# Two halves of the first attention's scale, value copies around the second's, and the order of loads and of the split ahead of the product keys

## The edit

`row_scale` gets `parts`; each part works on its own columns, and the VectorE side is cut into a beginning (add epsilon) and a rest. A `table` function runs one square root whose result is not used.

```diff
+def row_scale(nc, ctx, mv, scale, rms, name, parts=1):
...
+    def on_vector_begin(dve, part=0):
+        at = columns(part)
+        dve.tensor_scalar(a[:, at], mv[:, at, 1], LN_EPS, None, ALU.add).then_inc(a_ready, 1)
+
+    def on_vector_rest(dve, part=0):
...
+    def table(act):
+        act.activation(root[:], a[:], ACT.Sqrt)
```

```diff
+            if fresh:
+                scale_act(act, 0)
             if not route:
                 spread_keys()
-            if fresh:
-                scale_act(act)
...
+                if fresh and i == SECOND_SCALE:
+                    scale_act(act, 1)
...
             if fresh:
                 statistics(0, 2)
+                dve.wait_ge(fresh_ready, TILES // 2)
+                scale_begin(dve, 0)
...
             if fresh:
-                statistics(2, 4)
-                dve.wait_ge(fresh_ready, TILES)
-                scale_dve(dve)
+                scale_rest(dve, 0)
...
                 normalise(i + 3, t + (c + 3) // 2, (c + 3) % 2)
+                if fresh and i in (-2, -1):
+                    statistics(i + 4, i + 5)
+                if fresh and i == SECOND_SCALE:
+                    dve.wait_ge(fresh_ready, TILES)
+                    scale_begin(dve, 1)
+                if fresh and i == SECOND_SCALE + 1:
+                    scale_rest(dve, 1)
...
+SECOND_SCALE = 11
```

```diff
             if not fresh:
-                scale_dve(dve)
-            if route:
-                normalise(0, 0, 0)
-                route.begin(dve, mv, scale)
+                scale_begin(dve)
             dve.memset(vals[:, :, :, DK:DK + 1], 1.0)
             dve.memset(pr[:, :, :, UW:UC * P], 0.0)
             for b in range(B):
+                if route and b == B // 2:
+                    scale_rest(dve)
+                    normalise(0, 0, 0)
...
+            if route:
+                route.begin(dve, mv, scale)
```

```diff
-            sp.dma_start(up[:], up_d).then_inc(up_loaded, 16)
...
             load(1)
+            sp.dma_start(up[:], up_d).then_inc(up_loaded, 16)
             load(2)
...
             step(PAIRS - 2, 0, turns=False)
+            sqrt_table(act)
...
             norm(0)
+            split(0, 0)
             norm(1)
-            split(0, 0)
```

More of the change, by code:

```diff
@@ L36 @@
 E8, CAP = 8, N // 8
-def row_scale(nc, ctx, mv, scale, rms, name):
-    var = mv[:, :, 1]
+def row_scale(nc, ctx, mv, scale, rms, name, parts=1):
     a = ctx.enter_context(nc.sbuf_tensor(name + "_a", [P, TILES], F32))
@@ L53, in row_scale, with columns, settle @@
     rounds = 2 if rms else 1
+    width = TILES // parts
+    n = [0]
+    def columns(part):
+        return slice(part * width, (part + 1) * width)
+    def on_vector_begin(dve, part=0):
+        at = columns(part)
+        dve.tensor_scalar(a[:, at], mv[:, at, 1], LN_EPS, None, ALU.add).then_inc(a_ready, 1)
+    def on_vector_rest(dve, part=0):
+        at = columns(part)
+        var = mv[:, at, 1]
+        def settle(ins):
+            ins.then_inc(step, 1)
+            n[0] += 1
+            dve.wait_ge(step, n[0])
+        for k in range(rounds):
+            if k > 0:
+                settle(dve.tensor_tensor(t[:, at], scale[:, at], scale[:, at], ALU.mult))
+                settle(dve.tensor_tensor(t[:, at], t[:, at], var, ALU.mult))
+                dve.tensor_scalar(a[:, at], t[:, at], RMS_EPS, None, ALU.add).then_inc(a_ready, 1)
+            dve.wait_ge(root_ready, part * rounds + k + 1)
+            settle(dve.reciprocal(r[:, at], root[:, at]))
+            settle(dve.tensor_tensor(t[:, at], r[:, at], r[:, at], ALU.mult))
+            dve.wait_ge(a_ready, part * rounds + k + 1)
+            settle(dve.tensor_tensor(t[:, at], t[:, at], a[:, at], ALU.mult))
+            settle(dve.tensor_scalar(t[:, at], t[:, at], -0.5, 1.5, ALU.mult, ALU.add))
+            if k == 0:
+                settle(dve.tensor_tensor(scale[:, at], r[:, at], t[:, at], ALU.mult))
+            else:
+                settle(dve.tensor_tensor(r[:, at], r[:, at], t[:, at], ALU.mult))
+                settle(dve.tensor_tensor(scale[:, at], scale[:, at], r[:, at], ALU.mult))
@@ L55, in on_vector, with on_scalar @@
     def on_vector(dve):
-        n = 0
+        on_vector_begin(dve)
+        on_vector_rest(dve)
+    def on_scalar(act, part=0):
+        at = columns(part)
         for k in range(rounds):
[L58 to L98, removed]
+            act.wait_ge(a_ready, part * rounds + k + 1)
+            act.activation(root[:, at], a[:, at], ACT.Sqrt).then_inc(root_ready, 1)
+    def table(act):
+        act.activation(root[:], a[:], ACT.Sqrt)
+    if parts > 1 or not rms:
+        return on_vector_begin, on_vector_rest, on_scalar, table
@@ L101, in attention @@
+    return on_vector, on_scalar, table
 def attention(nc, tag, x_in, x_out, mv, ctxT, wqT, wkT, wvT, woT, bmask, ident_d, rope=None, mask=None,
@@ L198, in attention @@
             "av_ready", "sum_inv", "o_ready", "out_ready", "res_done", "stats"))
-        scale_dve, scale_act = row_scale(nc, ctx, mv, scale, False, tag + "_ln")
+        scale_begin, scale_rest, scale_act, sqrt_table = row_scale(nc, ctx, mv, scale, False, tag + "_ln", 2 if fresh else 1)
         NCONST = 4 + (4 if rope else 1) + (1 if mask is not None else 0) + (2 if route else 0)
@@ L983, in product_key_experts @@
         out_ready, summed, stats = sem("out_ready"), sem("summed"), sem("stats")
-        scale_dve, scale_act = row_scale(nc, ctx, mv, scale, True, "pe_ln")
+        scale_dve, scale_act, sqrt_table = row_scale(nc, ctx, mv, scale, True, "pe_ln")
         STEPS = 13
```

## The program it belongs to

```python
x = x + xattn0(_layernorm(x), ctx)            # 16 heads of 16, 77 context rows
x = x + product_keys(_layernorm(x))           # rmsnorm, 8 heads, top 8 of 64 x 64 experts
x = x + xattn1(_layernorm(x), ctx, mask)      # the same with rotary positions and a mask
x = x + routed(_layernorm(x))                 # 8 experts, each takes at most 512 tokens

def _layernorm(x, eps=1e-05):
    m = mean(x); v = var(x)
    return (x - m) / sqrt(v + eps)

def product_keys(x):                          # shortened
    xn = x * rsqrt(mean(x * x) + 1e-6) * norm_w
    q = (xn @ w_q.T).reshape(b, t, 8, 2, 128)
    ...                                       # top 8 of sim1 and of sim2, top 8 of their 64 sums
    hidden = gelu(xn . expert_down[fi]) * relu(fs)
    return sum(hidden * expert_up[fi])
```

## The kernel as it stood

| what | value |
|---|---|
| median of three runs | 1774.57 us (1773.08 to 1776.31) |
| the profiled execution's own time | 1773.8 us |
| span of its trace | 1772.1 us |
| mean granted TensorE clock | 0.959 |
| TensorE (PE) busy | 1630.9 us, 92% |
| VectorE (DVE) busy | 1324.0 us, 75% |
| ScalarE (ACT) busy | 674.8 us, 38% |

### One profiled run, no edit

The page is one execution under the profiler, slowest core; times in us unless marked ns, Lnnn a source line. Parts: engine busy times, 40 slices in busy tenths (PEclk is TensorE's granted clock), DMA queues, the critical chain, the costliest instruction groups (busy, mean ns, idle before and its releaser), DMA issues. The chain is left out here.

```text
span 1772.1 us, 46118 instructions
## 1 busy us (share of the span) xinstructions
PE 1630.9 (92%) x18004; PEld 1372.5 (77%) x18004; DVE 1324.0 (75%) x5007; ACT 674.8 (38%) x1826; POOL 132.9 (7%) x181
## 2 busy tenths in 40 slices
PE   2999995899999999999999999999977799999577
PEld 1899993688888888888888888788866688888445
DVE  5566773888888888888888788788892677787544
ACT  1877993422123113213212212312201577766322
POOL 2000000000000000000000000000000211114334
PEclk7999997999999999999999999999988799999779
DMA  8211113000111011011010000000001213223131
GB/s 267 83 47 57 57 52 140 7 2 17 16 32 26 9 32 32 3 31 32 3 32 27 10 18 26 27 2 13 15 2 50 38 56 102 91 80 94 60 118 59
DMA packets 67383, 82.68 MB, mean 47 GB/s; under 512 B 16316, under 2 KB 59014, under 8 KB 66647
## 3 DMA queue, kind: packets, MB, share of 16 engines
q1 hardware_dynamic: 55286, 58.53, 11.7%
q0 software_dynamic: 7712, 16.88, 3.2%
q10 hardware_dynamic: 4160, 4.19, 0.7%
HBM read 59.32 MB, written 25.30 MB: 48 GB/s over the span
## 5 line engine op out<-in xcount | busy, mean ns | idle before, releaser
L1086 PE MATMUL pe_ps_o<-pe_up,pb_hid 128*128 128x256 f32 x2048 | 449.9, 381 | 1.4 <-DVE pb_hid L1301 1.4
L1086 PEld LDWEIGHTS pe_ps_o<-pe_up,pb_hid 128*128 128x128 f32 x2048 | 388.0, 191 | 53.5 <-DVE pb_hid L1301 1.6
L1063 PE MATMUL pe_ps_h<-pe_x_hi,pb_halves 128*128 128x256 f16 x2048 | 357.5, 274 | 1.1 <-ACT pb_hid L1156 1.1
L1156 ACT ACTIVATE pb_hid<-pe_ps_h,pb_back 128x512 f32<-128x512 f32 x256 | 175.9, 687 | 417.2 <-PE pe_ps_h L1063 417.1
L1063 PE MATMUL pe_ps_h<-pe_x_lo,pb_halves 128*128 128x256 f16 x1024 | 279.6, 273 | 0.0
L501 ACT ACTIVATE a_pr<-a_ps_s,a_mx 128x77 f32<-128x77 f32 x1024 | 240.4, 361 | 22.2 <-DVE a_mx L575 20.7
L1301 DVE TENSOR_TENSOR pb_hid<-pb_hid,pe_ps_w 128x512 f32<-128x512 f32 x256 | 164.5, 684 | 100.0 <-PE pe_ps_w L1076 99.5
L1063 PEld LDWEIGHTS pe_ps_h<-pe_x_hi,pb_halves 128*128 128x128 f16 x2048 | 200.5, 98 | 29.7 <-ACT pb_hid L1156 1.4
L399 PE MATMUL a_ps_v<-a_vals_bd,a_pT 128*128 128x136 f32 x1280 | 190.0, 279 | 0.5 <-ACT a_pT L492 0.5
L575 DVE TENSOR_REDUCE a_mx<-a_ps_s 128x4 f32<-128x308 f32 x256 | 121.8, 476 | 91.8 <-PE a_ps_s L373 91.6
L1076 PEld LDWEIGHTS pe_ps_w<-pe_cols,pe_rows 64*128 64x128 f16 x8192 | 131.8, 97 | 69.3 <-issue 69.3
(11 more groups left out here) (240 smaller groups left out, 2147.9 us busy)
## 6 DMA issues: line engine op xcount, KB each, us to landing
slots_d<-in_blank SPq DMA_DIRECT2D x8, 520.0 KB, 10.2
pb_halves<-in_x ACTq DMA_DIRECT2D x4, 1024.0 KB, 14.8
a_xa<-in_x POOLq DMA_DIRECT2D x32, 128.0 KB, 2.3
a_xr<-in_x SPq DMA_DIRECT2D x32, 128.0 KB, 2.1
pb_hid<-in_down SPq DMA_DIRECT2D x1, 4096.0 KB, 18.4
x<-a_xo SPq DMA_DIRECT2D x32, 128.0 KB, 1.7
pe_x<-x SPq DMA_DIRECT2D x16, 256.0 KB, 10.3
pe_up<-in_up SPq DMA_DIRECT2D x1, 4096.0 KB, 13.9
```

What stands on the lines that cost most here:

```text
L1063: last = pe.matmul(ps_h[:, g % 2, j, :], w_part[:, c, f, :], x_part[:, p, c, :], start=(c == 0 and n == 0), stop=(c == DC - 1 and n == 2))
L1086: last = pe.matmul(ps_o[:, q, :], hid[:, p, f, q * P:(q + 1) * P], up[:, f, :], start=(f == 0), stop=(f == NF - 1))
L1156: act.activation(hid[:, p, 2 * g:2 * g + 2, :], ps_h[:, g % 2], ACT.Gelu, scale=back[:, 0:1]).then_inc(hid_ready, 1)
```

## On the chip

New time over old: 0.9927, so faster.

| what | before | changed |
|---|---|---|
| median | 1774.49 us (four runs, 1773.08 to 1776.31) | 1761.90 us (four runs, 1760.51 to 1762.43) |
| the profiled execution's own time | 1773.8 us | 1762.43 us |
| span of its trace | 1772.1 us | 1760.7 us |
| mean granted TensorE clock | 0.959 | 0.965 |
| TensorE busy | 1630.9 us | 1632.1 us |

The ratio of the runs is 0.9927, with a 95% interval from 0.9911 to 0.9942: 12.6 us or 0.7% faster. The busy times hardly moved, so nothing was made cheaper; waits went away.

The account below looks back on a forecast made before the run. The prediction took the kernel as bound by TensorE nearly everywhere, with gains only at three stage openings where TensorE is empty. It summed 10.2 + 1 + 1.5 = 12.7 us, from 1774.6 to 1762.0 us, range 1758 to 1766.

Parts of the forecast that it names:

- The main cause: Product keys' opening: the largest piece of the gain, 10.2 us in sum.
- 9.2 us for this: Product keys' opening: with the split first, it can start at 297.55 us instead of 306.78.
- a table load taken out of the stage: Product keys' opening: square-root table, 1.28 us, loaded in the idle end of the stage before; about 1.0 us more.
- the 4 MB table now comes later: Product keys: output rows asked for some 4 us later, needed only after the 16 hidden groups, so no cost.
- First attention: First attention: 3 us kept at the opening against 1.5 to 2 us lost in the steady stretch; net 1 us.
- 3 us of the 6 us of statistics: First attention's opening: over 6 us of statistics move into the two filling steps; 3 us of gain kept.
- the second half's square root: First attention's steady stretch: two table loads and an activation, 2.8 us of ScalarE; 1.5 to 2 us lost.
- the missing idle time of the filling steps: First attention: the two filling steps have some idle time for the moved statistics, but not for all.
- a wait for the tokens of the next tiles: First attention's filling: the next tiles' tokens compete with the same large loads as before.
- Second attention: Second attention's opening: TensorE's 3.44 us wait for the first value copies shortens; 1.5 us gained.
- The failed step: Second attention: value copies come earlier, but key projections then wait for constants still landing; 1.5 us counted.

## Review

### Why the prediction was right in its sum and wrong in one step

**The main cause: 10 us in the opening of the product keys, as forecast.** The second stage takes the tokens in pairs of tiles, and TensorE can begin its similarities when VectorE has split the turned tokens of pair 0 into two fp16 parts. The kernel before finished the turned tokens of pair 0 at 297.55 us but could split them only at 306.78, because VectorE first had to normalise pair 1, whose tokens had been asked for behind a 4 MB table. The prediction put the gain at 9.2 us for this, 1.0 us for a table load taken out of the stage, 10.2 us together. Measured between the stage's first work and its first one-hot rows (`pe_rows`, the chosen indices written out as rows with a single one): 52.33 us before and 42.08 in the changed kernel, 10.25 us. With only the two orders of this opening changed (the split ahead of pair 1, pair 1's load ahead of the table), the kernel before went from 1773.56 to 1764.56 us, 9.0 us of the 12.6. Its trace shows 9.4 us at the one-hot rows, so about 0.9 is left for the table load, which no kernel changed by itself: in the changed kernel the stage's first root starts 0.21 us after the stage's first work instead of 1.25. That the 4 MB table now comes later cost nothing: the gain is whole at the first one-hot rows and still whole at the end of the stage (0.63 us more, in the changed kernel's trace).

**Which half did it.** Either half would have brought most of it: with the split order alone the opening is 7.9 us shorter, with the load order alone 6.8. They remove one wait at two places. With the split order alone VectorE still stood 7.70 us for pair 1, only later, ahead of the first winners; with the load order alone the split still stood behind a wait of 4.23 us. The prediction credited the split order with the whole 9.2 us and did not say that the load order is needed for the last 1.5 us.

**First attention: right in both sizes, 1 us forecast, 1.29 measured, but with one cause that it did not name.** The prediction kept 3 us of the 6 us of statistics moved out of the opening: the first attended tile (`a_o`) was ready at 52.77 us instead of 55.71, 2.94 us earlier, and so were the tiles up to 11. It charged 1.5 to 2 us for the second half's square root in the full pipeline: at tile 12 the lead was down to 1.28 us, a loss of 1.66, and stayed so to the last tile (282.51 against 283.80). These are the rows of the tiles 0 and 12, the kernel before and then the changed one:

```profile
55.71 0.42 DVE L744 TENSOR_TENSOR a_o<-a_ps_v,a_rs 128x256 f32<-128x256 f32 x1
...
148.98 0.42 DVE L744 TENSOR_TENSOR a_o<-a_ps_v,a_rs 128x256 f32<-128x256 f32 x1
```

```profile
52.77 0.42 DVE L759 TENSOR_TENSOR a_o<-a_ps_v,a_rs 128x256 f32<-128x256 f32 x1
...
147.70 0.42 DVE L759 TENSOR_TENSOR a_o<-a_ps_v,a_rs 128x256 f32<-128x256 f32 x1
```

The first normalised tile came 5.86 us earlier, so 2.92 us were lost while the pipeline filled. The last quarter of the statistics held VectorE for 3.2 us from 39.77, ScalarE waited for it, and the matmuls at 49.11 us in the kernel before came at 44.52 in the changed one, 4.59 us earlier: 1.3 us lost. Ahead of them TensorE had stood idle for 2.09 us (0.80 before), and behind them it ran for a while at half its clock where the kernel before had the full one; the query at 51.70 came at 48.76, 2.94 us earlier, which is the other 1.65 us. The prediction named the missing idle time of the filling steps and a wait for the tokens of the next tiles. The first is seen; no wait for tokens is, and the kernel before had one of 1.76 us. The lower clock was not in the prediction. No run tested this share by itself. The windows, the kernel before and then the changed one (length, busy PE, PEld, DVE, ACT, POOL, granted clock, DMA share, GB/s):

```profile
50.00:52.00 2.00, 2.00 (x19) 1.88 (x18) 0.98 (x3) 1.97 (x9) 0.00 (x0) 1.00 0.04 14
```

```profile
46.00:48.00 2.00, 2.00 (x10) 1.73 (x9) 0.80 (x2) 1.92 (x9) 0.00 (x0) 0.50 1.08 461
```

Over all kernels measured, the stage behind this attention began between 288.89 and 289.76 us in the four traces with the old first attention and between 286.79 and 287.88 in the four with the new one, so the gain is clear and 1.29 is at its low end.

ScalarE's timeline at the second half's root shows the price, two table loads around 0.22 us of work, back to back:

```profile
137.47 1.28 ACT L93 ACT_TABLE_LOAD   x1
138.76 0.22 ACT L93 ACTIVATE a_ln_root<-a_ln_a 128x16 f32<-128x16 f32 x1
139.00 1.28 ACT L503 ACT_TABLE_LOAD   x1
```

The Trainium skill, "ScalarE: Activation LUTs", section "What ACT_TABLE_LOAD costs", puts a switch at 1283 ns of loading and some 1380 ns of draining. The trace agrees on the first number (1.28 us) and shows no drain of that size here: from the load at 137.47 to the next function at 140.29 two switches and the root took 2.82 us in all, so here the measurement decides.

**Second attention: wrong in sign, +1.5 us forecast, -1.62 measured.** The failed step is "They come earlier, but the key projections then wait for constants still landing, so I count 1.5 us". This stage opens with the value projections of the context (16 passes on TensorE), then the key projections (four groups of four matmuls), which also wait for constants, and from them come the first scores. The value copies did come earlier and the pause of 3.44 us went. But the constants let the key projections start only 8.9 us after the stage's first matmul, where they had started 9.5 us after it before (1376.05 - 1366.59); so there was little to gain at their start, 0.6 us. And TensorE, having finished the values, now stood idle for 5.25 us. In the kernel before the clock was low behind the pause of 3.44 us, and that fell on the second half of the value passes (eight in 3.70 us, where the changed kernel ran all sixteen in 3.65); TensorE had worked from 1372.56 on, so that only the first of the four groups of key projections ran at the low level of the clock and three at the high one. In the changed kernel it went into them from idleness, and three groups ran at the low level. The groups took 7.29 us (1363.32 to 1370.61) instead of 5.12 (1376.05 to 1381.17), 2.17 us more; 0.56 - 2.17 is the -1.6 measured. The rows of the kernel before:

```profile
1366.59 2.53 PE L339 MATMUL a_ps_s<-ea_wv,ea_cT 128*77 128x256 f32 x8 [3.52 <-PEq L920]
...
1376.05 2.17 PE L348 MATMUL a_ps_s<-ea_cT,ea_wk 128*128 128x308 f32 x4
1378.06 1.20 PE L348 MATMUL a_ps_s<-ea_cT,ea_wkr 128*128 128x308 f32 x4
...
1392.78 0.44 PE L371 MATMUL a_ps_s<-a_mb,a_identb 128*128 128x308 bf16 x1 [6.11 <-DVEq L680]
```

The windows show the granted clock (third number from the end), first over the second half of the value passes in the kernel before, then over the idle stretch and the key projections in the changed one:

```profile
1372.50:1376.00 3.50, 3.44 (x8) 2.20 (x9) 0.75 (x3) 0.48 (x1) 0.00 (x0) 0.50 0.44 120
```

```profile
1358.00:1363.00 5.00, 0.07 (x1) 0.00 (x0) 2.04 (x12) 1.77 (x2) 2.77 (x4) 0.97 0.76 222
1363.00:1369.00 6.00, 5.68 (x11) 3.87 (x12) 1.58 (x4) 0.00 (x0) 3.08 (x5) 0.50 0.48 51
```

0.50 is the lower level, 1.2 GHz, and 1.00 the upper, 2.4 GHz. A group of four matmuls takes 2.1 us at the lower and 1.04 at the upper. Shown by three kernels: with the old order of this stage put back the opening is 26.19 us again instead of 27.81; with extra matmuls that keep TensorE working until the constants are there, once twenty and once eleven, the window over the projections shows 1.00, and from the first projection to the first scores it is 15.76 us instead of 18.91. With eleven of them the opening took 25.68 us; with twenty it took 27.88, as the filling itself ran 3.2 us past the constants. None of these differences can be seen in whole times: with the old order put back the kernel took 1760.10 us, with eleven 1760.40, and the changed kernel 1761.90. The loss is not the same in each execution: the old order took 26.19 to 26.25 us in four traces and 25.24 in a fifth, where the low clock was over before the key projections. The wait for the constants by itself isn't the loss: in the changed kernel it ended earlier than the key projections began before.

**How the sum came out all the same.** Forecast 10.2 + 1 + 1.5 = 12.7 us, measured 12.6 between medians. The pieces from the two traces are 10.25 + 1.29 - 1.62, and 1.48 us more (0.63 in the rest of the product keys, 0.85 behind the second attention's first scores) that the prediction did not have; with them the traces differ by 11.4 us. The other 1.2 us is scatter: the profiled execution of the changed kernel was 0.5 us above its median, that of the kernel before 0.7 us below. So the missing 3.1 us of the second attention were covered by things that nobody forecast, and the close hit of the total is in part luck. The 1.48 us can be scatter as well: the kernel with only the product keys' opening changed has the code of the kernel before in these pieces, and its trace was 1.75 us longer in the first and 0.70 us shorter in the second.

### What to carry to other kernels

At the opening of a stage, look for the first operand that waits behind a large transfer, and for an in-order engine that stands at that wait while the work which frees the bottleneck is already possible; here the two were one wait, and mending either brought most of it (7.9 and 6.8 of 9.4 us). Before counting a gain from work that starts earlier, find what the next work waits for beside it: here the constants were the limit, so there was little to gain, and closing up TensorE's work ahead of that wait moved the idle gap to just before the key projections, and they ran at the lower clock. A gain in a filling pipeline has to be followed to the first tile that comes out; of 5.86 us at the first normalised tile 2.94 were left at the first attended one, and 1.28 behind the late square root.

### What the runs showed of the hardware

- A pause of 5.25 us right ahead of four groups of matmuls put three of them at the lower clock: they took 7.29 us, against 5.12 with a pause of 3.44 us and eight slow passes ahead of them. Spreading the same work over the wait was better here than finishing it early.
- Where the lower clock falls differs between executions of the same code. Behind the same idle stretch of 3.5 us, the first eight value passes of the second attention took 2.53 us in one trace of the old order and 3.67 in another; the sixteen of the new order took 3.65 in two traces and 5.34 in a third.
- A square root whose result is not used, run in the idle end of the stage before, kept the table load of 1.28 us out of the next stage's opening: its first root started 0.21 us after the stage's first work instead of 1.25.
- A small load asked for behind a large one waited for it. Pair 1's 256 KB, asked for at 295.17 behind the 4 MB table, reached VectorE at 306.13, 11 us later, with the table itself landed 13.9 us after it was asked for at 291.50; asked for ahead of the table at 292.83 it was there at 296.99, 4.2 us later. The Trainium skill, "DMA: Bandwidth & Descriptors", section "Queues, rings and completion order", says that each ring's descriptors are taken in order; both loads come from the same issuing engine, and the trace agrees.
- A float32 matmul of 77x256 appears as two passes of 0.22 us at the upper clock, 0.44 us for one instruction of the program (40 passes in 8.80 us).
